# A state-space scan on Trainium2: each step of 1024 columns scanned as two of 512, and ScalarE's zero column left out

## The chip, the cores and the metric

The kernel runs on one core of a Trainium2 chip. The metric is the device time of one execution in microseconds (us), the median of three runs: 2613.99 us for the kernel before (2613.43 to 2616.7).

## What is computed

Four sublayers, each followed by a residual addition and a layer norm, on x of shape 8 x 512 x 256 (batch, time, features), all in fp32: a Mamba block, a mixture of 8 experts (top 1), a second Mamba block, and a feed-forward layer with butterfly matrices. The change lies in the two Mamba blocks. Cut to its core, each of them is:

```
xz = x @ in_proj_w.T ; x, z = split(xz)
u = silu(causal_conv(x) + bias)                       # 512 channels
dt_low, B, C = split(u @ x_proj_w.T)                  # 16 states
delta = softplus(dt_low @ dt_proj_w.T + dt_proj_b)
dA = exp(delta[..., None] * A)                        # A = -exp(A_log)
dBu = delta[..., None] * B * u[..., None]
h = 0
for t in time:                                        # 512 steps of time
    h = dA[t] * h + dBu[t]                            # per batch, channel and state
    y[t] = sum over states of h * C[t]
out = ((y + u * D) * silu(z)) @ out_proj_w.T
```

## The kernel before, in words

The recurrence over time is done by VectorE's scan instruction, which walks along the free dimension and keeps `state = data0 * state + data1`. Time (L = 512) lies in the free dimension. The 128 partitions hold 32 channels for each of 4 groups of states. One batch has 4 chunks of 128 channels (`C`), each chunk 2 pairs of states per group (`PAIRS`), and each pair 4 sets of 32 channels (`Q`): 32 steps a batch (`STEPS`), 8 batches, 2 Mamba blocks, 512 steps in all. One step treats two states for 128 partitions: 2 x 512 columns.

A step goes through five engines, each with its own written order, tied by semaphores that count steps:

- GpSimd, `input_terms` (L586): dBu of the step, `du_rep` times the rows of B, into `dbu`, a ring of 6 buffers in SBUF.
- ScalarE, `decays` (L830, L832): dA of the step, the exponential of `delta_rep` times a per-partition factor, one activation for each of the two states, into `ring`, 2 buffers of 2 x 512 columns in PSUM. It starts when the step two back has been read out (`prod_made`), or, where GpSimd reads out, scanned (`scan_done`).
- VectorE, `scan` (L1380): one scan over the 1024 columns. Both states share it, so the second must start from zero: ScalarE writes a zero into the first decay of the second state (L830), and the exponential of that state begins at column 1. The result goes back into `ring`, or, in one step of four (`by_pool`, step number mod 4 is 1), into `dbu`.
- VectorE, `read_out` (L1390): result times the rows of C, into `prod`; GpSimd does it (L598) in the one step of four.
- TensorE, `state_sum` (L1147): sums the products over the states.

Into this row of steps each engine has further work of the batch woven, at step numbers that stand in tables: ScalarE copies and activates the projections and the convolution of the next batch and applies SiLU, Exp and Ln to it (L771, L776, L795, L799, L808); VectorE multiplies by the gate (L1397), adds the residual (L1406) and takes the statistics of the norm (L1439). SP's queue refills `delta_rep` and `du_rep` by DMA, held by the counts of decays and terms (`spread_chunk`). VectorE waits for the decays (`dA_ready`) and the terms (`dbu_made`) ahead of the scan. In the routing of the experts VectorE also scans, over 256 and over 8 columns (L1547, L1556).

Of the kernel before, what the change touches and what calls it, by code (L numbers as in the profile page):

```python
# [5 lines left out]
ALU = mybir.AluOpType  # L6
ACT = mybir.ActivationFunctionType
# [9 lines left out]
def build(nc, hbm, out):  # L17
    P = 128
    B, L, D = hbm["L0_x"].shape
# [23 lines left out]
    with ctx:  # L43
        def sb(name, shape, dt=FP32):
            return ctx.enter_context(nc.sbuf_tensor(name, shape, dt))

        def sem(name):
            return ctx.enter_context(nc.semaphore(name))
# [8 lines left out]
        zero_col = sb("zero_col", [P, 1])  # L57
# [30 lines left out]
        DBU = 6  # L88
# [3 lines left out]
        with ExitStack() as own:  # L92
            def sb1(name, shape, dt=FP32):
                return own.enter_context(nc.sbuf_tensor(name, shape, dt))
# [6 lines left out]
            delta_rep = sb1("delta_rep", [P, 2, Q, L])  # L101
# [4 lines left out]
            dbu = sb1("dbu", [P, DBU, 2, L])  # L106
# [66 lines left out]
        ring = ctx.enter_context(nc.psum_tensor("ring", [P, 2, 2, L], FP32))  # L173
# [31 lines left out]
        dA_ready, dbu_made, scan_done = sem("dA_ready"), sem("dbu_made"), sem("scan_done")  # L205
# [42 lines left out]
        def flat(t):  # L248
            return t.rearrange("p n l -> p (n l)")
# [4 lines left out]
        def is_last(b):  # L254
# [8 lines left out]
                     out=(21, 21, 23, 23))  # L263
# [16 lines left out]
        def by_pool(t):  # L280
            return t % Q in POOL_READ
# [9 lines left out]
        def by_dma(g, c):  # L291

            return c > 0 or g % B > 0

        def spread_count(g, c):
            n = C * g + c
            return sum(by_dma(*divmod(m, C)) for m in range(n + 1) if m % 2 == n % 2)
# [4 lines left out]
        def dve_reads(t):  # L302
            return sum(not by_pool(i) for i in range(t + 1))
# [420 lines left out]
        def _(act):  # L724
# [85 lines left out]
            def spread_delta(g, i):  # L810

                act.wait_ge(rep_ps, 2 * Q * (g // B) + 2 * i + 1)
                nc.scalar.activation(delta_rep[:, 0, i, :], spread_bank(i, 0), ACT.Copy).then_inc(delta_copied, 1)

            def decays(g, s):

                c, j, q = s // (PAIRS * Q), s // Q % PAIRS, s % Q
                if by_dma(g, c):
                    act.wait_ge(rep_loaded[c % 2], 32 * Q * spread_count(g, c))
                else:  # L820
                    if j == 0:
                        spread_delta(g, q)
                    act.wait_ge(delta_copied, Q * (g // B) + q + 1)
                t = STEPS * g + s - 2
                if t >= 0:
                    if by_pool(t):
                        act.wait_ge(scan_done, t + 1)
                    else:
                        act.wait_ge(prod_made, dve_reads(t))
                nc.scalar.activation(ring[:, s % 2, 1, 0:1], zero_col[:, :], ACT.Copy)  # L830
                for i in range(2):
                    a = nc.scalar.activation(ring[:, s % 2, i, i:L], delta_rep[:, c % 2, q, i:L], ACT.Exp,  # L832
                                             scale=a_neg[:, c, q, 2 * j + i:2 * j + i + 1])
                a.then_inc(dA_ready, 1)

# [8 lines left out]
            def mamba(lay):  # L844
# [23 lines left out]
                for b in range(B):  # L868
                    g = b + lay * B
                    for s in range(STEPS):  # L870
                        decays(g, s)
                        for c in range(C):
                            if s == ACT_AT["z"][c]:
# [499 lines left out]
        def _(dve):  # L1373
            def scan(g, s):

                dve.wait_ge(dA_ready, STEPS * g + s + 1)
                dve.wait_ge(dbu_made, STEPS * g + s + 1)
                t = STEPS * g + s
                decay, term = flat(ring[:, s % 2, :, :]), flat(dbu[:, t % DBU, :, :])
                nc.vector.tensor_tensor_scan(out=term if by_pool(t) else decay, data0=decay, data1=term, initial=0.0,  # L1380
                                             op0=ALU.mult, op1=ALU.add).then_inc(scan_done, 1)

            def read_out(g, s):

# [68 lines left out]
            def mamba(lay):  # L1453
# [25 lines left out]
                for b in range(B):  # L1479
                    g = b + lay * B  # L1480
                    for s in range(STEPS):
                        scan(g, s)
                        if not by_pool(s):
                            read_out(g, s)
                        for c in range(C):
                            if s == DVE_AT["gate"][c]:
                                if c < C - 1:
                                    gate(g, c)
                                elif b:
                                    gate(g - 1, c)  # L1490
                        if b:
                            for h in range(2):
                                if s == DVE_AT["res"][h]:
                                    residual(b - 1, g - 1, h)
                            if s == DVE_AT["stats"]:
                                dve.wait_ge(res_done, 2 * g)
                                ge(dve, norm_done, norm_no("mamba", lay, b - 1))
                                norm_stats(b - 1, norm_no("mamba", lay, b - 1))
                        if lay and s == DVE_AT["expert"] and b + EARLY < B:
                            add_expert(b + EARLY)  # L1500
                            dve.wait_ge(norm_done, norm_no("expert", 0, b + EARLY))
                            norm_stats(b + EARLY, norm_no("expert", 0, b + EARLY))
# [219 lines left out]
```

## Time and profile before

| | |
|---|---|
| median of 3 runs | 2613.99 us |
| the profiled execution | 2614.12 us |
| its span | 2612.4 us |
| VectorE (DVE) busy | 1912.5 us, 73% |
| GpSimd (POOL) busy | 1878.4 us, 72% |
| TensorE (PE) busy | 1857.6 us, 71% |
| ScalarE (ACT) busy | 1315.6 us, 50% |
| granted TensorE clock, mean | 0.827 |

The span is what the trace covers, and busy time is the sum of the instructions' listed times on an engine; consecutive instructions can overlap a little at their ends, so a listed time can be longer than the distance to the next start. Rows of a timeline have: start in us, length in us, engine, line of the kernel, operation, output and inputs, shapes, count of merged instructions, and in brackets the idle time of that engine before, with what ended it. Rows of waits have: who waited for whom, us in total, times, longest us. Rows of groups have: line, engine, operation, names, shapes, count, then busy us and mean ns, then idle before it. Rows of stretches have: the stretch, its length, and for each engine its busy us with the number of instructions, then the granted clock, the DMA share and GB/s.

### The profile page before, as it was taken

What the parts mean: (1) busy time and instruction counts of PE and PEld (TensorE: products, weight loads), DVE (VectorE), ACT (ScalarE), POOL (GpSimd) and SP (SyncE); (2) the same over time, 40 slices, a digit from 0 to 9 for tenths busy, and PEclk for the clock granted to TensorE, in tenths of its full rate; (3) what the DMA queues carried; (4) which work ended last, traced back from release to release, by engine and by line L of the source; (5) the groups of instructions that cost most, each with busy time, mean ns of one, the idle gap of its engine ahead of it and who ended that gap; (6) DMA issues with size and microseconds to landing.
All of it is one profiled execution on the core that took longest, in us unless ns stands there. A gap on an engine that the chain in (4) does not pass through costs nothing. (4 is left out here: it accounts for less than half of the span.)

```text
span 2612.4 us, 27799 instructions
## 1 busy us (share of the span) xinstructions
PE 1857.6 (71%) x8664; PEld 900.3 (34%) x8664; DVE 1912.5 (73%) x1495; ACT 1315.6 (50%) x2450; POOL 1878.4 (72%) x1018
## 2 busy tenths in 40 slices
PE   6756767667685380999996747576756767448997
PEld 2212222222221160888883211222212222115765
DVE  4999999999999924000034999999999999992222
ACT  4757667575665420222233565656656667442121
POOL 3899999999999905980003889999999999980000
PEclk8888878888787665999997878787887878778999
DMA  6563534635345134786543435445354543612000
GB/s 173 166 153 98 129 100 104 153 93 128 101 110 147 47 123 166 255 304 196 188 145 106 109 86 137 103 101 134 77 146 106 129 112 85 152 41 77 33 32 24
DMA packets 194528, 318.06 MB, mean 122 GB/s; under 512 B 32210, under 2 KB 83794, under 8 KB 192099
## 3 DMA queue, kind: packets, MB, share of 16 engines
q1 hardware_dynamic: 188162, 289.28, 41.7%
q0 software_dynamic: 6240, 27.27, 2.9%
q8 instruction: 60, 0.98, 0.2%
q14 instruction: 66, 0.53, 0.1%
HBM read 251.99 MB, written 56.10 MB: 118 GB/s over the span
## 5 line engine op out<-in xcount | busy, mean ns | idle before, releaser
L586 POOL TENSOR_TENSOR dbu<-du_rep,rows_bc 128x1024 f32<-128x1024 f32 x512 | 1196.3, 2363 | 91.1 <-DVE du_rep L1434 45.7
L1380 DVE TENSOR_TENSOR_SCAN ring<-ring,dbu 128x1024 f32<-128x1024 f32 x384 | 876.5, 2283 | 9.4 <-ACT ring L832 9.4
L832 ACT ACTIVATE ring<-delta_rep,a_neg 128x512 f32<-128x512 f32 (+1 forms) x1024 | 658.1, 674 | 0.4
L1147 PE MATMUL y<-prod,stack 128*32 128x512 f32 x2048 | 354.9, 828 | 184.0 <-DVE prod L1390 109.2
L1390 DVE TENSOR_TENSOR prod<-ring,rows_bc 128x1024 f32<-128x1024 f32 x384 | 470.2, 1224 | 13.2
L830 ACT ACTIVATE ring<-zero_col 128x1 f32<-128x1 f32 x512 | 87.6, 171 | 637.2 <-DVE prod L1390 583.1
L598 POOL TENSOR_TENSOR prod<-dbu,rows_bc 128x1024 f32<-128x1024 f32 x128 | 301.6, 2356 | 38.4 <-DVE dbu L1380 38.3
L1380 DVE TENSOR_TENSOR_SCAN dbu<-ring,dbu 128x1024 f32<-128x1024 f32 x128 | 291.9, 2280 | 30.9 <-ACT ring L832 30.9
L1143 PE MATMUL y<-u,skip 32*32 32x512 f32 x512 | 100.0, 863 | 266.6 <-DVE prod L1390 253.0
L1588 DVE TENSOR_TENSOR yt<-pj,b 128x512 f32<-128x512 f32 x23 | 15.9, 692 | 330.3 <-PE pj L1273 330.3
L1147 PEld LDWEIGHTS y<-prod,stack 128*32 128x32 f32 x2048 | 67.7, 136 | 444.5 <-issue 267.4
L1080 PE MATMUL pj<-xs,taps 32*32 32x509 f32 (+3 forms) x1792 | 200.2, 589 | 7.6 <-ACT xs L764 7.6
L541 POOL TENSOR_SCALAR ve<-mv 128x4 f32<-128x4 f32 x32 | 7.3, 227 | 274.3 <-DVE mv L1443 273.1
L664 POOL DMA_INDIRECT yg<-y_sorted,dest x32 | 31.9, 998 | 216.9 <-DMA y_sorted<-yt 208.3
L1106 PE MATMUL pj<-xT,w_in 128*128 128x512 f32 x256 | 143.0, 711 | 44.6 <-ACT yz L804 40.7
L1273 PE MATMUL pj<-w,hid 128*128 128x256 f32 x736 | 162.7, 380 | 0.0
L1273 PEld LDWEIGHTS pj<-w,hid 128*128 128x128 f32 x736 | 138.6, 191 | 17.4
L1096 PE MATMUL pj<-xd_row,w_dt 16*128 16x512 f32 (+1 forms) x112 | 87.4, 920 | 77.8 <-ACT delta L790 48.1
L1069 PE MATMUL pj<-xT,w_in 128*128 128x512 f32 x224 | 115.7, 665 | 34.2 <-ACT xT L728 34.2
L1653 DVE TENSOR_TENSOR x<-x,pj 128x512 f32 x16 | 11.0, 688 | 160.0 <-PE pj L1352 160.0
L1143 PEld LDWEIGHTS y<-u,skip 32*32 32x32 f32 x512 | 11.6, 121 | 325.8 <-DVE prod L1390 287.6
L928 ACT ACTIVATE hid<-ring,b 128x256 f32<-128x256 f32 x92 | 38.5, 470 | 168.8 <-PE ring L1260 168.8
(190 smaller groups left out, 2670.4 us busy)
## 6 DMA issues: line engine op xcount, KB each, us to landing
delta_rep<-chunk_scratch SPq DMA_DIRECT2D x248, 256.0 KB, 4.5
du_rep<-chunk_scratch SPq DMA_DIRECT2D x248, 256.0 KB, 7.2
w<-in_W SPq DMA_DIRECT2D x46, 1024.0 KB, 5.7
rows_bc<-xdbl_scratch SPq DMA_DIRECT2D x256, 128.0 KB, 2.9
chunk_scratch<-delta SPq DMA_DIRECT2D x62, 256.0 KB, 2.3
chunk_scratch<-du SPq DMA_DIRECT2D x62, 256.0 KB, 2.8
bf_w<-in_up_w POOLq DMA_DIRECT2D x7, 1024.0 KB, 7.0
bf_w<-in_down_w POOLq DMA_DIRECT2D x7, 1024.0 KB, 8.5
```

The costliest lines, as they stand in the source:

```text
L586: nc.gpsimd.tensor_tensor(out=dbu[:, t % DBU, :, :], in0=du_rep[:, c % 2, i:i + 1, :].broadcast_to([P, 2, L]), in1=rows_bc[:, 0, 2 * j:2 * ...
L598: nc.gpsimd.tensor_tensor(out=prod[:, t % PRODS, :, :], in0=dbu[:, t % DBU, :, :], in1=rows_bc[:, 1, 2 * j:2 * j + 2, :], op=ALU.mult).the ...
L830: nc.scalar.activation(ring[:, s % 2, 1, 0:1], zero_col[:, :], ACT.Copy)
L832: a = nc.scalar.activation(ring[:, s % 2, i, i:L], delta_rep[:, c % 2, q, i:L], ACT.Exp, scale=a_neg[:, c, q, 2 * j + i:2 * j + i + 1])
L1069: i = nc.tensor.matmul(pj[:, c % 2, :], w_in[:, k, c * P:(c + 1) * P], xT[:, k, :], start=(k == 0), stop=(k == K - 1))
L1080: i = nc.tensor.matmul(pj[rows, c % 2, k:L], taps[rows, c, PAD - k, :], xs[rows, c % 2, 0:L - k], start=(k == 0), stop=(k == PAD), tile_po ...
L1106: i = nc.tensor.matmul(pj[:, c % 2, :], w_in[:, k, DI + c * P:DI + (c + 1) * P], xT[:, k, :], start=(k == 0), stop=(k == K - 1))
L1143: nc.tensor.matmul(y[rows, c % 2, :], skip[rows, c, :], half(u, g)[rows, c, :], start=True, stop=False, tile_position=(DL * q, DL * q))
L1147: m = nc.tensor.matmul(y[DL * q:DL * (q + 1), c % 2, :], stack[:, :], prod[:, (Q * n + q) % PRODS, i, :], start=False, stop=(j == PAIRS - ...
L1273: m = nc.tensor.matmul(banks[6 + s][:, r * D:(r + 1) * D], hid[:, f, r * P:(r + 1) * P], w2[:, s, f, :], start=(f == 0), stop=(f == FB - 1))
L1380: nc.vector.tensor_tensor_scan(out=term if by_pool(t) else decay, data0=decay, data1=term, initial=0.0, op0=ALU.mult, op1=ALU.add).then_in ...
L1390: nc.vector.tensor_tensor(out=prod[:, s % PRODS, :, :], in0=ring[:, s % 2, :, :], in1=rows_bc[:, 1, 2 * j:2 * j + 2, :], op=ALU.mult).then ...
```

## The change

In `decays` ScalarE no longer writes the zero column, and the second state's exponential covers all 512 columns. In `scan` VectorE issues two scans of 512 columns for one of 1024, each from the initial value zero; the signal `scan_done` comes with the second. Both waits stay ahead of the first.

```diff
@@ -827,9 +827,8 @@
                         act.wait_ge(scan_done, t + 1)
                     else:
                         act.wait_ge(prod_made, dve_reads(t))
-                nc.scalar.activation(ring[:, s % 2, 1, 0:1], zero_col[:, :], ACT.Copy)
                 for i in range(2):
-                    a = nc.scalar.activation(ring[:, s % 2, i, i:L], delta_rep[:, c % 2, q, i:L], ACT.Exp,
+                    a = nc.scalar.activation(ring[:, s % 2, i, :], delta_rep[:, c % 2, q, :], ACT.Exp,
                                              scale=a_neg[:, c, q, 2 * j + i:2 * j + i + 1])
                 a.then_inc(dA_ready, 1)
 
@@ -1376,9 +1375,11 @@
                 dve.wait_ge(dA_ready, STEPS * g + s + 1)
                 dve.wait_ge(dbu_made, STEPS * g + s + 1)
                 t = STEPS * g + s
-                decay, term = flat(ring[:, s % 2, :, :]), flat(dbu[:, t % DBU, :, :])
-                nc.vector.tensor_tensor_scan(out=term if by_pool(t) else decay, data0=decay, data1=term, initial=0.0,
-                                             op0=ALU.mult, op1=ALU.add).then_inc(scan_done, 1)
+                for i in range(2):
+                    decay, term = ring[:, s % 2, i, :], dbu[:, t % DBU, i, :]
+                    h = nc.vector.tensor_tensor_scan(out=term if by_pool(t) else decay, data0=decay, data1=term,
+                                                     initial=0.0, op0=ALU.mult, op1=ALU.add)
+                h.then_inc(scan_done, 1)
```

## Rows read from the trace of the kernel before

**Rows 1.** Stretches: the two scan stages.

```profile
57.00:925.00 868.00, 571.60 (x2784) 183.47 (x2784) 836.34 (x549) 548.35 (x1015) 816.18 (x400) 0.80 0.46 115
...
1445.00:2355.00 910.00, 577.77 (x2800) 183.86 (x2792) 887.42 (x601) 555.73 (x1031) 847.75 (x435) 0.80 0.44 108
```

**Rows 2.** All waits of VectorE from 57 to 925 us.

```profile
DVE dbu L1380 <- ACT ring L832: 21.4, 8, 3.0
DVE ring L1380 <- ACT ring L832: 3.4, 7, 1.0
```

**Rows 3.** All waits of VectorE from 1445 to 2355 us.

```profile
DVE dbu L1380 <- ACT ring L832: 9.5, 4, 3.0
DVE ring L1380 <- ACT ring L832: 6.0, 8, 2.3
```

**Rows 4.** The longest wait of GpSimd from 57 to 925 us.

```profile
POOL prod L598 <- DVE dbu L1380: 17.3, 10, 7.7
```

**Rows 5.** Groups of instructions over the whole span: the scans.

```profile
L1380 DVE TENSOR_TENSOR_SCAN ring<-ring,dbu 128x1024 f32<-128x1024 f32 x384 | 876.5, 2283 | 9.4 <-ACT ring L832 9.4
...
L1380 DVE TENSOR_TENSOR_SCAN dbu<-ring,dbu 128x1024 f32<-128x1024 f32 x128 | 291.9, 2280 | 30.9 <-ACT ring L832 30.9
```

**Rows 6.** Timeline of VectorE in the middle of the first scan stage.

```profile
449.87 2.29 DVE L1380 TENSOR_TENSOR_SCAN ring<-ring,dbu 128x1024 f32<-128x1024 f32 x1
452.19 1.22 DVE L1390 TENSOR_TENSOR prod<-ring,rows_bc 128x1024 f32<-128x1024 f32 x1
...
453.93 2.28 DVE L1380 TENSOR_TENSOR_SCAN dbu<-ring,dbu 128x1024 f32<-128x1024 f32 x1
456.13 2.27 DVE L1380 TENSOR_TENSOR_SCAN ring<-ring,dbu 128x1024 f32<-128x1024 f32 x1
...
464.12 2.30 DVE L1380 TENSOR_TENSOR_SCAN ring<-ring,dbu 128x1024 f32<-128x1024 f32 x1 [0.41 <-ACT ring L832]
```

**Rows 7.** The two short scans of the routing: source lines, min/median/max ns.

```profile
L1547 DVE TENSOR_TENSOR_SCAN cum<-restart,tot x1: 691/691/691, 984.6 to 984.6; 128x256 f32<-128x256 f32 x1
...
L1556 DVE TENSOR_TENSOR_SCAN end_tile<-ones,n_tiles x1: 174/174/174, 986.0 to 986.0; 128x8 f32<-128x8 f32 x1
```

**Rows 8.** Four statistics in a row on VectorE: timeline, and their source line.

```profile
473.83 1.40 DVE L1439 BATCH_NORM_STATS2 stats<-x 128x6 f32<-128x256 f32 x4
...
L1439 DVE BATCH_NORM_STATS2 stats<-x x128: 407/409/428, 254.9 to 2603.7; 128x6 f32<-128x256 f32 x96, 128x6 f32 x32
```

**Rows 9.** Timeline: ScalarE ahead of a long wait, and VectorE's scan behind it.

```profile
430.32 0.17 ACT L830 ACTIVATE ring<-zero_col 128x1 f32<-128x1 f32 x1 [1.45 <-DVE prod L1390]
430.43 1.28 ACT L832 ACTIVATE ring<-delta_rep,a_neg 128x512 f32<-128x512 f32 x2
...
435.55 1.91 ACT L776 ACTIVATE u<-u 128x2048 f32<-128x2048 f32 x1
...
437.36 0.16 ACT L830 ACTIVATE ring<-zero_col 128x1 f32<-128x1 f32 x1
...
437.52 1.28 ACT L832 ACT_TABLE_LOAD   x1
438.82 1.30 ACT L832 ACTIVATE ring<-delta_rep,a_neg 128x512 f32<-128x512 f32 x2
...
440.15 2.29 DVE L1380 TENSOR_TENSOR_SCAN dbu<-ring,dbu 128x1024 f32<-128x1024 f32 x1 [3.00 <-ACT ring L832]
```

**Rows 10.** The stretch of that chain, ScalarE alone: busy, clock, DMA share, GB/s.

```profile
430.30:440.10 9.80, 9.70 (x12) 0.83 0.85 189
```

**Rows 11.** Timeline of ScalarE ahead of the short wait at 464.12.

```profile
461.33 0.15 ACT L830 ACTIVATE ring<-zero_col 128x1 f32<-128x1 f32 x1
461.49 1.28 ACT L832 ACT_TABLE_LOAD   x1
```

**Rows 12.** Timeline of ScalarE at the start of the last layer.

```profile
2372.24 1.28 ACT L984 ACT_TABLE_LOAD   x1
2374.36 0.69 ACT L984 ACTIVATE f_hid<-ring,gelu_b 128x512 f32<-128x512 f32 x1 [0.84 <-PE ring L1339]
```

## The prediction

> **What bounds the kernel now.** I read the stretches first. In the two scan stages (57 to 925 and 1445 to 2355 us, together 1778 of the 2612.4 us) VectorE is busy 836.3 of 868 and 887.4 of 910 us, GpSimd 816.2 and 847.8, ScalarE and TensorE under two thirds [rows 1]. Between and behind them TensorE sets the pace, and the change touches nothing there. So the question is what VectorE costs per step, and whether GpSimd, nearly as full, could be the true limit. The waits answer that. Inside the two stages VectorE waits for ScalarE's decays and for nothing else: 21.4 + 9.5 = 30.9 us in 12 waits ahead of scans that write `dbu`, 3.4 + 6.0 = 9.4 us in 15 ahead of scans that write `ring` [rows 2, 3]. No row there has VectorE waiting for GpSimd, while GpSimd waits for VectorE (17.3 us in the first stage) [rows 4]. VectorE is the bound there, with 27 interruptions by ScalarE that sum to 40.3 us.
>
> The step itself is in VectorE's timeline. Start to start, a scan (2.29) is followed by its own product after 2.32 us (449.87 to 452.19), since the product waits for the scan. A scan whose successor needs nothing from it is followed after 2.20 us (453.93 to 456.13): the successor starts 0.08 us before the scan is listed as finished [rows 6]. I went through the timeline of both stages: 384 pairs of the first kind have 2.29 to 2.34, 114 of the second kind 2.19 to 2.21. The mean scan is 2283 ns into `ring` and 2280 ns into `dbu` [rows 5].
>
> **The change part by part.**
>
> 1. *One scan of 1024 columns becomes two of 512, 512 times.* The price of a scan of another length is in the routing, where VectorE scans 256 columns in 0.69 us (691 ns by its source line) and 8 columns in 0.17 (174 ns) [rows 7]. Slope from 8 to 256: 517/248 = 2.085 ns a column; from 256 to 1024: (2283 - 691)/768 = 2.073. So a scan of 512 takes 691 + 256 x 2.08 = 1223 ns, and two are listed with 2.45 us instead of 2.28. VectorE's busy time should therefore rise by about 512 x 0.163 = 83 us. That is not the price: what counts is start to start. The first of the two has a successor that needs nothing from it, so it occupies 2.20 - 512 x 2.08/1000 = 1.135 us, and the second runs its full 1.223 us to the product. Together 2.358 for 2.283: **+0.07 us a step** (0.064 with the steeper slope, 0.076 with the flatter one). In steps whose state goes to `dbu` it is the same sum with the overlap at the other end. The first of the pair carries no signal to a semaphore and the second no wait. Does that alter the fixed part? Four statistics of 256 columns, where only the last signals, are listed 1.40 us from first start to last end at 0.41 each (L1439): three pitches of 0.33, again 0.08 less than the listed time, and no less than that [rows 8]. So I take 0.07, on VectorE's path in every step: 512 x 0.07 = **+35.8 us**. Bounds: 0 (the fixed part vanishes) and 0.157 (no overlap: 691 - 256 x 2.085), that is 0 and +80 us. I take the value near the low middle because it comes from the very instruction with the very kind of successor.
>
> What of it could lie beside other work? Only the 40.3 us in which VectorE waits anyway.
>
> 2. *The zero column goes.* ScalarE issues 512 fewer instructions of 0.17 us, but they overlap their neighbours: the exponential starts 0.11 us after the zero when ScalarE was idle (430.32 to 430.43), and behind a long activation the zero ran in that one's tail: the activation ends at 435.55 + 1.91 = 437.46, the zero starts 437.36, and the table load 437.52, so only about 0.05 us lies on the path [rows 9]. In a step in which VectorE doesn't wait for the decays this is worth nothing, as ScalarE is idle over a third of the time [rows 1]. In a wait of VectorE it counts. The 3.00 us wait at 440.15 is a chain on ScalarE without a gap from 430.32: decays, table load, SiLU of z, bias, SiLU of u, zero, table load, decays, end 440.12; ScalarE is busy 9.70 of the 9.80 us [rows 9, 10]. It loses 0.11 + 0.05, about 0.15 us. The 0.41 us wait at 464.12 [rows 6] has the same form behind the logarithm: the zero in that one's tail at 461.33, the table load at 461.49 [rows 11], and one more zero a step earlier; also about 0.15 us. The exponentials over 512 columns instead of 511 add one column in 0.64 us, nothing.
>
> 3. *What VectorE's longer steps do to those waits.* Each chain is released by VectorE (the product or scan two steps back), and two scans lie between that release and the wait, so VectorE arrives 2 x 0.07 = 0.14 us later. Each of the 27 waits shrinks by 0.15 + 0.14 = 0.29 us. By the timeline they are alike from batch to batch: the ten of 3.00 become 2.71, the twelve of 0.40 become 0.11, two of 0.48 become 0.19, and three single ones (1.00, 1.24, 2.34) lose the same: 27 x 0.29 = **-7.8 us**.
>
> 4. *Other waits that could be new.* The change adds no wait; the two that stood ahead of the scan now stand ahead of the first half, and behind them only that step's second half and product. GpSimd gets a scan's buffer back 0.07 us later a step; it already waits for VectorE [rows 4], so it waits longer and VectorE not at all. The DMA that refill `delta_rep` and `du_rep` wait on counts of decays and terms that come later by the same shift as their readers. Removing the zero changes what carries the wait on the product: the first exponential. At the start of the last layer a table load runs at 2372.24, before the activation behind it was released by PE at 2374.36 [rows 12], so a load can pass a wait. In the decays the zero now stands between wait and load; without it, 32 loads of 1.28 us may move ahead of their wait. In the chain of 437 to 440 that brings nothing, because ScalarE came there without idling [rows 10].
>
> Sum: 35.8 - 7.8 = +28.0 us. The profiled execution took 2614.12 us (span 2612.4 and 1.7 around it), the median of the three runs is 2613.99, so both give **2642 us**, +1.1%.
>
> **A rule of the Trainium skill.** The row shows a successor starting 0.08 us before a scan's listed end [rows 6]. The Trainium skill, "VectorE: DVE Perf Modes", section "The DRAIN you can't avoid", says that the next operation doesn't start until the pipe is empty, with or without a semaphore, and then that one which isn't held starts earlier. By its first half alone the full fixed part would be paid, which is rival B below. The section on the TRN2 errata of that page of the Trainium skill has many small tiles paying a per-instruction cost that one large tile pays once; with its figure of 58 cycles at 0.96 GHz an estimate by it is 60 ns, or 31 us over 512 steps. The sum above stands on the rows alone.
>
> **The rivals.**
>
> B, *no overlap between the halves*: both are scans of one state register and the second may start only when the first has drained. Then c, the added time per step, is 0.157 us. For it: a product waiting for its scan does start 0.03 us after its end [rows 6]. Against: the 114 scan-after-scan pairs at 2.20. Price: 512 x 0.157 = 80.4; the waits shrink by 0.15 + 0.31 = 0.46 us each, the twelve small ones by no more than 0.40: 11.7. Net +68.7, 2683 us.
>
> C, *the loads pass their waits*: ScalarE's chains lose up to another 1.28 us. From the waits left in 3.: ten of 2.71 lose 1.28 (12.8), twelve lose their last 0.11 (1.3), two their 0.19 (0.4), the single ones 0.71, 0.95 and 1.28 (2.9): 17.4 in all. Net +10.6, 2625 us. Against: the chain in [rows 9, 10] has no idle time in which a load could be hidden.
>
> D, *not slower*: the fixed part of a VectorE instruction belongs to the wait and the signal, and a pair that has neither between its halves pays it once. Then c = 0, and ScalarE's 0.15 us in 27 waits is all that is left: -4.1, 2610 us. It decides below c = 0.009 us: the net is 512c - 27 x (0.15 + 2c) = 458c - 4.05. Against: the unsignalled statistics [rows 8].
>
> E, *the addition is hidden*: GpSimd is the real limit, and VectorE's 0.07 falls into time that it would wait anyway; 2610 to 2615 us. For it: GpSimd is busy 94% of the scan stages [rows 1]. Against: it waits for VectorE, never the reverse [rows 2 to 4].
>
> **How the numbers follow.** Forecast (A) 0.80, B 0.07, C 0.04, D 0.04, E 0.03, and 0.02 for something else. A's own range, by c from 0.064 to 0.076 and waits that shrink by 0.15 to 0.4 us, is 2636 to 2651. The range 2625 to 2656 takes in A with some margin for c up to 0.10, and the edge of C; left out are B, D and E, 14 to 16 in 100. This kernel's measurement can tell about 0.2% (5.2 us) from no change. Slower by more than that: A, B, C, 0.91 and half of the rest, 0.92. Within: E and most of D, 0.06. Faster: 0.02.
>
> **What would show it.** Two scans of about 1.22 us, the second starting 1.13 to 1.14 us after the first; first scan to product 2.39 instead of 2.32. VectorE's busy time up by 83 us while the span grows by 28. Waits of VectorE on `ring` of 2.7 us where they were 3.00, and 0.1 where they were 0.40. No instruction at the place of L830 on ScalarE, busy there down 512 x 0.17 = 87 us with the time not following. Wrong would be: a pitch of 1.22 between the halves (B), 1.07 (D), a table load that starts while ScalarE still waits and large waits of 1.4 us (C), or a row in which VectorE waits for GpSimd (E). The expert stage and the last layer should keep their lengths; a shift there would be outside the argument.

## The result and the profile after

The changed kernel takes 2625.08 us (median of 5 runs, 2623.83 to 2630.05) beside 2614.48 for the kernel before (2613.43 to 2617.9): a ratio of 1.004, interval 1.0026 to 1.0055. It is slower, as forecast, but by 10.6 us (7 to 14 by the interval) where 28 were forecast; the time lies at the lower edge of the range. The profiled execution has a span of 2622.6 us, 10.2 more than before.

The busy times of the changed kernel, from the page of its profile:

```profile
PE 1847.0 (70%) x8664; PEld 895.3 (34%) x8664; DVE 1933.4 (74%) x2007; ACT 1270.5 (48%) x1938; POOL 1879.0 (72%) x1018
```

512 instructions more on VectorE, 512 fewer on ScalarE. VectorE's busy time rose by 20.9 us (1912.5 to 1933.4), ScalarE's fell by 45.1. The prediction had 83 and 87, because it (and the explanation of the columns ahead of it) took a busy time for the sum of listed times; where instructions overlap, the page counts the stretch once. The groups show it: 768 halves of 1211 ns would be 930 us, and the row has 894.9.

The groups that answer to [rows 5], the columns as there:

```profile
L831 ACT ACTIVATE ring<-delta_rep,a_neg 128x512 f32<-128x512 f32 x1024 | 664.0, 682 | 689.4 <-DVE prod L1391 623.9
L1380 DVE TENSOR_TENSOR_SCAN ring<-ring,dbu 128x512 f32<-128x512 f32 x768 | 894.9, 1211 | 1.5 <-ACT ring L831 1.4
...
L1380 DVE TENSOR_TENSOR_SCAN dbu<-ring,dbu 128x512 f32<-128x512 f32 x256 | 297.8, 1204 | 28.2 <-ACT ring L831 28.2
```

The timeline of VectorE around the same step as in [rows 6, 9] (two halves stand in one row, x2, with the length of both):

```profile
427.36 2.33 DVE L1380 TENSOR_TENSOR_SCAN dbu<-ring,dbu 128x512 f32<-128x512 f32 x2
429.60 2.32 DVE L1380 TENSOR_TENSOR_SCAN ring<-ring,dbu 128x512 f32<-128x512 f32 x2
431.96 1.22 DVE L1391 TENSOR_TENSOR prod<-ring,rows_bc 128x1024 f32<-128x1024 f32 x1
433.10 2.34 DVE L1380 TENSOR_TENSOR_SCAN ring<-ring,dbu 128x512 f32<-128x512 f32 x2
435.47 1.22 DVE L1391 TENSOR_TENSOR prod<-ring,rows_bc 128x1024 f32<-128x1024 f32 x1
...
442.96 2.34 DVE L1380 TENSOR_TENSOR_SCAN dbu<-ring,dbu 128x512 f32<-128x512 f32 x2 [2.76 <-ACT ring L831]
```

From a step's first scan to its product it is now 2.37 us (433.10 to 435.47) where it was 2.32, and from a pair that nobody waits for to the next scan 2.24 (427.36 to 429.60) where it was 2.20. Unrounded over all 384 and 114 cases the means went from 2.317 to 2.365 and from 2.198 to 2.245: c = **0.048 us a step**, not 0.07. The large wait is 2.76, not 3.00.

VectorE's waits on the decays, over the whole span, before 30.9 and 9.4 us in 27 times:

```profile
DVE dbu L1380 <- ACT ring L831: 28.2, 12, 2.9
...
DVE ring L1380 <- ACT ring L831: 1.4, 3, 0.5
```

So 29.6 us in 15 waits: the twelve short ones of 0.40 us are gone (one is left in the trace with 0.12, too short to be listed). ScalarE's chain ahead of the large one, now without its zeros:

```profile
433.28 1.30 ACT L831 ACTIVATE ring<-delta_rep,a_neg 128x512 f32<-128x512 f32 x2 [1.59 <-DVE prod L1391]
...
438.41 1.91 ACT L776 ACTIVATE u<-u 128x2048 f32<-128x2048 f32 x1
440.34 1.28 ACT L831 ACT_TABLE_LOAD   x1
441.63 2.52 ACT L831 ACTIVATE ring<-delta_rep,a_neg 128x512 f32<-128x512 f32 x4
```

The whole difference, 10.2 us of span, can be counted from the distances between starts on VectorE in the two scan stages: +24.6 for the second scan (512 x 0.048); -10.6 for less waiting on ScalarE; -0.9 because a scan that no longer waits behind a residual addition overlaps its end again; -2.9 in 16 row additions of the second stage (below). Before, between and behind the stages the two traces differ by less than half a microsecond each.

### The profile page after: what moved, and what is told of

The parts are those of the page before. It is cut to its first block and busy times, and to the rows that moved or that the text cites. A ratio compares the mean times of both kernels' runs of the same rounds, so it can differ in the third digit from the quotient of the medians.

```text
span 2622.6 us, 27799 instructions
## 1 busy us (share of the span) xinstructions
PE 1847.0 (70%) x8664; PEld 895.3 (34%) x8664; DVE 1933.4 (74%) x2007; ACT 1270.5 (48%) x1938; POOL 1879.0 (72%) x1018
## 5 line engine op out<-in xcount | busy, mean ns | idle before, releaser
L831 ACT ACTIVATE ring<-delta_rep,a_neg 128x512 f32<-128x512 f32 x1024 | 664.0, 682 | 689.4 <-DVE prod L1391 623.9
L1380 DVE TENSOR_TENSOR_SCAN ring<-ring,dbu 128x512 f32<-128x512 f32 x768 | 894.9, 1211 | 1.5 <-ACT ring L831 1.4
L1146 PE MATMUL y<-prod,stack 128*32 128x512 f32 x2048 | 348.3, 814 | 179.1 <-DVE prod L1391 135.5
L1380 DVE TENSOR_TENSOR_SCAN dbu<-ring,dbu 128x512 f32<-128x512 f32 x256 | 297.8, 1204 | 28.2 <-ACT ring L831 28.2
L1105 PE MATMUL pj<-xT,w_in 128*128 128x512 f32 x256 | 139.2, 694 | 43.1 <-ACT yz L804 38.9
L1120 PE MATMUL pj<-w_out,yz 128*128 128x256 f32 x512 | 118.9, 392 | 1.6 <-DVE yz L1398 1.6
```

The costliest lines, as they stand in the source:

```text
L831: a = nc.scalar.activation(ring[:, s % 2, i, :], delta_rep[:, c % 2, q, :], ACT.Exp, scale=a_neg[:, c, q, 2 * j + i:2 * j + i + 1])
L1105: i = nc.tensor.matmul(pj[:, c % 2, :], w_in[:, k, DI + c * P:DI + (c + 1) * P], xT[:, k, :], start=(k == 0), stop=(k == K - 1))
L1120: m = nc.tensor.matmul(pj[:, i // 2, (i % 2) * D:(i % 2 + 1) * D], half(yz, g)[:, c, i * P:(i + 1) * P], w_out[:, c, :], start=(c == 0), s ...
L1146: m = nc.tensor.matmul(y[DL * q:DL * (q + 1), c % 2, :], stack[:, :], prod[:, (Q * n + q) % PRODS, i, :], start=False, stop=(j == PAIRS - ...
L1380: h = nc.vector.tensor_tensor_scan(out=term if by_pool(t) else decay, data0=decay, data1=term, initial=0.0, op0=ALU.mult, op1=ALU.add)
```

## The experiments

The theory after the result: the second scan costs 0.048 us, a part of the waits on ScalarE shrinks, and nothing else. The rivals: another fixed cost that the overlap hides, ScalarE's writes into PSUM disturbing the scan, and GpSimd as the true bound.

**VectorE's part alone.** The kernel before with this:

```diff
-                decay, term = flat(ring[:, s % 2, :, :]), flat(dbu[:, t % DBU, :, :])
-                nc.vector.tensor_tensor_scan(out=term if by_pool(t) else decay, data0=decay, data1=term, initial=0.0,
-                                             op0=ALU.mult, op1=ALU.add).then_inc(scan_done, 1)
+                for i in range(2):
+                    decay, term = ring[:, s % 2, i, :], dbu[:, t % DBU, i, :]
+                    h = nc.vector.tensor_tensor_scan(...)
+                h.then_inc(scan_done, 1)
```

> The kernel before with VectorE's part of the change alone: two scans of 512, ScalarE still writes its zero column and starts the second exponential at column 1. Theory: the second scan costs 0.048 us a step start to start (2.365 instead of 2.317 us from a step's first scan to its product in the trace of the changed kernel), 512 x 0.048 = 24.6 us, and VectorE's 27 waits on ScalarE shrink by only 2 x 0.048 = 0.10 us each (2.6 us): +22 us against before, about 2636 us, large waits of 2.90 us instead of 2.76. Rival (ScalarE's zero was worth nothing): the same 2625 us as the changed kernel, with the waits at 2.76.

Measured: 2631.36 us, ratio 1.0057 (1.0044 to 1.0071) to the kernel before at 2615.3 in the same comparison: +16.1 us. Its waits on the decays:

```profile
DVE dbu L1381 <- ACT ring L832: 29.7, 12, 2.9
...
DVE ring L1381 <- ACT ring L832: 3.9, 14, 1.0
```

The large waits are 2.90 as expected (3.00 - 2 x 0.048), so the zero column is worth something, and the rival falls. But the short waits went from 0.40 to 0.175, more than two times 0.048: their chain on ScalarE has no idle time back to the step at 450, and four scans of VectorE lie beside it, not two (0.19 of the 0.225 us). Waiting fell by 6.7 us in all, not by 2.6, and the row additions took 3.8 us less: 14.1 us from the two stages. In the profiled execution another 3.3 us lie outside them; their cause stays open.

**ScalarE's part alone.** The kernel before with this:

```diff
-                nc.scalar.activation(ring[:, s % 2, 1, 0:1], zero_col[:, :], ACT.Copy)
-                    a = nc.scalar.activation(ring[:, s % 2, i, i:L], delta_rep[:, c % 2, q, i:L], ACT.Exp,
+                    a = nc.scalar.activation(ring[:, s % 2, i, :], delta_rep[:, c % 2, q, :], ACT.Exp,
```

> ScalarE's part alone: no zero column, both exponentials over 512 columns, one scan over 1024 columns as before. The second state is then not started from zero; that reset is left out. Theory: only the chains of ScalarE that VectorE waits for gain, 0.15 us in each of 27 waits: -4 us, about 2610 us, large waits of 2.85 us. Rival (table loads move ahead of the wait that the zero used to carry): large waits of 1.6 us and 2593 us.

Measured: 2607.81 us, ratio 0.9965 (0.9953 to 0.9977): -7.5 us.

```profile
439.31 2.29 DVE L1379 TENSOR_TENSOR_SCAN dbu<-ring,dbu 128x1024 f32<-128x1024 f32 x1 [2.86 <-ACT ring L831]
...
DVE dbu L1379 <- ACT ring L831: 29.3, 12, 2.9
...
DVE ring L1379 <- ACT ring L831: 3.1, 5, 1.0
```

The large wait is 2.86 as expected, 0.14 less than before. No table load moved ahead of its wait: here and in the changed kernel each of the 32 starts 0.02 us behind the end of the activation in front of it. Of the fifteen waits ahead of `ring` five are still listed; the other ten are 0.08 to 0.09 us in the trace, too short for the list. So the short waits lost 0.32 us and not 0.15: their chain holds zeros at four steps in a row, not at two. The two parts add up to +8.6 us, and the whole change costs 10.6, which the intervals don't tell apart.

**Four scans a step.** The changed kernel with `range(4)` over quarters of 256 columns, each from zero.

```diff
-                for i in range(2):
-                    decay, term = ring[:, s % 2, i, :], dbu[:, t % DBU, i, :]
+                for i in range(4):
+                    part = slice(i % 2 * L // 2, (i % 2 + 1) * L // 2)
+                    decay, term = ring[:, s % 2, i // 2, part], dbu[:, t % DBU, i // 2, part]
```

> The changed kernel with four scans of 256 columns a step, each from zero; the state is not carried from one half of the time to the other, that part of the recurrence is left out. Theory: every scan more costs 0.048 us on VectorE's path, 3 x 0.048 = 0.144 a step, 73.7 us; the zero gives 4, the waits shrink by 0.29 more each where they are long enough (7): +63 us against before, about 2677 us, first scan to product 2.46 us. Rival (0.07 a scan, as the prediction took it): 0.21 a step, 107.5 - 4 - 10: +93 us, 2707 us.

Measured: 2668.06 us, ratio 1.0197 (1.0182 to 1.0213): +52.8 us.

```profile
448.11 2.43 DVE L1381 TENSOR_TENSOR_SCAN ring<-ring,dbu 128x256 f32<-128x256 f32 x4
450.57 1.23 DVE L1392 TENSOR_TENSOR prod<-ring,rows_bc 128x1024 f32<-128x1024 f32 x1
```

From first scan to product 2.46 us (448.11 to 450.57): 2.32 + 3 x 0.048, as the theory has it; 2.53 would have been the old price. Counted on VectorE: +73.7 for the scans, -14.3 waiting (26.0 us left), -0.9, and -4.3 in the row additions make 54.2. The price of a scan came as expected; the 10 us by which the kernel is faster than the +63 expected are more of the waits and the row additions.

**The scans by themselves.** Ahead of everything, with ScalarE and TensorE standing still:

```diff
+            def scans(out, first, second, n, width, follow):
+                V.tensor_tensor(out=prod[:, 6, :, :], in0=y[:, :, :], in1=dbu[:, 5, :, :], op=ALU.mult)
+                for k in range(n):
+                    part = slice(k * width, (k + 1) * width)
+                    i = V.tensor_tensor_scan(out=out[:, part], data0=first[:, part], data1=second[:, part],
+                                             initial=0.0, op0=ALU.mult, op1=ALU.add)
...
+            for out_, in_ in ((in_psum, in_psum), (out_sbuf, in_psum), (out_sbuf, in_sbuf)):
+                for width in (2048, 1024, 512, 256):
```

> The kernel before with a measurement ahead of everything on VectorE, while ScalarE and TensorE stand still: a product, then 2048 columns of scans that share no data (1 x 2048, 2 x 1024, 4 x 512, 8 x 256), then a product; decays and result both in PSUM, decays in PSUM and result in SBUF, both in SBUF. Its time says nothing; TensorE waits for the end of the measurement. Theory (the 0.015 us belongs to the first scan behind an instruction of another kind): in PSUM a scan of 512 is followed after 1.130 us when it stands behind the product and after 1.115 when it stands behind a scan; 1024: 2.198 and 2.183. Rival (the 0.015 us comes from ScalarE writing into PSUM at the same time): 1.115 and 2.183 in every place. What a scan costs beyond its columns: 0.048 us start to start in all sizes by the theory; 0.064 by the slope that the prediction used.

Its timeline, with decays and result in PSUM (the terms lie in SBUF throughout): a row of scans, and the product behind it that doesn't need them.

```profile
25.33 4.42 DVE L1681 TENSOR_TENSOR_SCAN ring<-ring,dbu 128x2048 f32<-128x2048 f32 x1
29.66 1.21 DVE L1684 TENSOR_TENSOR prod<-dbu 128x1024 f32<-128x1024 f32 x1
...
38.80 4.47 DVE L1681 TENSOR_TENSOR_SCAN ring<-ring,dbu 128x1024 f32<-128x1024 f32 x2
43.18 1.21 DVE L1684 TENSOR_TENSOR prod<-dbu 128x1024 f32<-128x1024 f32 x1
...
52.42 4.57 DVE L1681 TENSOR_TENSOR_SCAN ring<-ring,dbu 128x512 f32<-128x512 f32 x4
56.89 1.21 DVE L1684 TENSOR_TENSOR prod<-dbu 128x1024 f32<-128x1024 f32 x1
...
66.32 4.76 DVE L1681 TENSOR_TENSOR_SCAN ring<-ring,dbu 128x256 f32<-128x256 f32 x8
70.99 1.21 DVE L1684 TENSOR_TENSOR prod<-dbu 128x1024 f32<-128x1024 f32 x1
```

The same 2048 columns take 4.33, 4.38, 4.47 and 4.67 us in 1, 2, 4 and 8 scans: 0.05 for one more, 0.09 for two more, 0.20 for four more, that is 0.048 each. Unrounded, a scan that follows a scan has 0.581, 1.115 and 2.181 us to the next start with 256, 512 and 1024 columns: 0.048 us and 2.083 ns a column. The first scan behind the product has 0.597, 1.130 and 2.197: 0.016 more, once. With the result in SBUF, or all operands in SBUF, the distances are the same within 0.003 us. ScalarE stood still, so its writes are not the cause; the rival falls. Nor is it being the first of a pair: in the changed kernel a first half behind another scan has 1.115 us (114 steps), one behind a product 1.130. Shown is that the 0.016 us goes with the product in front; why it arises was not tested.

**A signal for each half.** The changed kernel with ScalarE's signal after each exponential:

```diff
-                a.then_inc(dA_ready, 1)
+                    a.then_inc((first_ready, dA_ready)[i], 1)
...
-                dve.wait_ge(dA_ready, STEPS * g + s + 1)
+                dve.wait_ge(first_ready, STEPS * g + s + 1)
...
+                    if i:
+                        dve.wait_ge(dA_ready, STEPS * g + s + 1)
```

> The changed kernel, but ScalarE signals after each exponential and each half scan waits for its own. Theory (what remains of the loss is c = 0.048 us a step against waits on ScalarE): the first half may start 0.61 us sooner, the distance of the two exponentials, so the ten large waits fall from 2.76 to 2.15 us and those of 0.24 to 0.53 nearly vanish: -8 us against the changed kernel, about 2617 us. Rival (a wait between the halves costs VectorE time of its own, say 0.02 us a step, or the fixed part grows): no gain or a loss, 2625 us or more, and a distance of more than 1.13 us between the halves in steps that don't wait.

Measured: 2617.9 us, ratio 1.001 to the kernel before (1.0001 to 1.0019) at 2614.94; against the changed kernel's 2625.08, from another comparison, 7 us less.

```profile
DVE dbu L1383 <- ACT ring L832: 22.8, 10, 3.4
...
DVE ring L1383 <- POOL dbu L587: 0.4, 1, 0.4
```

Nine of the ten large waits are 2.15 us and the tenth, at 222 us, is 3.4; of the others two are left (0.11 and 0.41). The distance between the halves behind a product stays at 1.130 us with a wait between them: a wait that is already fulfilled costs nothing there.

**Two scans only where VectorE waits.** The kernel before with the halves, their signals and no zero column in three steps of 32:

```diff
+        SPLIT = (16, 17, 24)
...
-                nc.scalar.activation(ring[:, s % 2, 1, 0:1], zero_col[:, :], ACT.Copy)
+                if s not in SPLIT:
+                    nc.scalar.activation(ring[:, s % 2, 1, 0:1], zero_col[:, :], ACT.Copy)
...
+                    if s in SPLIT and i == 0:
+                        a.then_inc(first_ready, 1)
...
+                if s in SPLIT:
+                    dve.wait_ge(first_ready, len(SPLIT) * g + SPLIT.index(s) + 1)
```

> The kernel before, with the two half scans, no zero column and a signal for each half only in steps 16, 17 and 24 of each batch, where VectorE's waits on ScalarE lie. Theory: the scans cost 48 x 0.048 = 2.3 us; the ten waits of 3.00 shrink by 0.61 (half signal), 0.16 (two zeros) and 0.05 (the longer step 16) to 2.18, the fourteen of 0.40 and 0.48 vanish, the three others shrink by 0.65 each: 2.3 - 8.2 - 5.8 - 2.0 = -13.7 us, about 2601 us. Rival (such savings are given back later, since GpSimd is nearly full too and would become the bound): within 5 us of the kernel before, with VectorE waiting for GpSimd's terms.

Measured: 2600.67 us, ratio 0.9945 (0.9932 to 0.9959): -14.3 us, the first version with the whole recurrence that is faster than both (ScalarE's part alone leaves out the reset of the second state).

```profile
436.27 2.34 DVE L1390 TENSOR_TENSOR_SCAN dbu<-ring,dbu 128x512 f32<-128x512 f32 x2 [2.20 <-ACT ring L836]
...
DVE dbu L1390 <- ACT ring L836: 19.8, 9, 2.2
...
DVE ring L1397 <- ACT ring L836: 3.3, 2, 2.4
DVE dbu L1390 <- POOL dbu L588: 2.2, 1, 2.2
```

The large wait is 2.20 (2.18 expected). One of them, at 328 us, is put down to GpSimd's term; at 2.19 us it is no longer than the others, so it cost nothing. Counted in the trace, waiting ahead of the scans fell by 13.7 us and not by the 16.0 of the expectation, so its nearness to -14.3 is in part chance.

**The row additions moved to GpSimd.** In the second scan stage VectorE adds the experts' rows to x, 16 operations of 256 columns with both inputs in SBUF. Before and after the change:

```profile
1503.48 7.47 DVE L1615 SCALAR_TENSOR_TENSOR x<-yg,w_top,x 128x256 f32<-128x256 f32 x4
...
1502.91 7.36 POOL L586 TENSOR_TENSOR dbu<-du_rep,rows_bc 128x1024 f32<-128x1024 f32 x3
```

```profile
1511.44 6.72 DVE L1616 SCALAR_TENSOR_TENSOR x<-yg,w_top,x 128x256 f32<-128x256 f32 x4
...
L1616 DVE SCALAR_TENSOR_TENSOR x<-yg,w_top,x x32: 472/486/2598, 1398.6 to 1868.0; 128x256 f32<-128x256 f32 x32
```

Four of them last 7.47 or 6.72 us. In the trace of either kernel 15 of the 16 last from 1.2 to 2.6 us, and each of these ends 0.28 us behind the end of a GpSimd product; the one with no GpSimd instruction beside it takes 0.47, and so do the 16 that run ahead of the second scan stage while no GpSimd instruction runs (0.47 to 0.49). So they are not slow by themselves. The first of four waits for the rest of the GpSimd instruction that it meets: 2.09, 1.92, 2.20 and 2.30 us before, 1.33, 1.16, 1.21 and 1.85 in the changed kernel. That is the whole difference of 2.9 us. To take them away:

```diff
+                nc.gpsimd.tensor_tensor(
+                    out=yg[:, :, :], in0=yg[:, :, :], op=ALU.mult,
+                    in1=w_top[:, t].rearrange("p (t o) -> p t o", o=1).broadcast_to([P, TT, D])).then_inc(scaled, 1)
+                pool.wait_ge(scaled, e - EARLY + 1)
+                a = nc.gpsimd.tensor_tensor(out=x[:, t, :], in0=yg[:, :, :], in1=x[:, t, :], op=ALU.add)
...
-                            add_expert(b + EARLY)
+                            dve.wait_ge(gathered_added, b + EARLY + 1)
```

> As the kernel with three split steps, and in the second scan stage GpSimd does the four weighted additions of the experts' rows (two operations over 1024 columns each) that VectorE does as 16 operations over 256 columns. Theory: those operations read both inputs from SBUF and each waits for the end of GpSimd's running one (up to 2.58 us listed where 0.47 is usual); they take 33 to 36 us of VectorE's path in the second scan stage, and their phase against GpSimd explains the 2.9 us that differ between the kernel before and the changed one there. Taken away: at most -33 us; GpSimd gets 19 us more work and comes near to being the bound, so -20 to -33 us against the kernel with three split steps, 2568 to 2581 us. Rival (those operations are slow by themselves, or GpSimd becomes the bound by the whole 19 us and more): less than -10 us, and VectorE waiting for GpSimd's terms.

Measured: 2597.48 us, ratio 0.9942 (0.9928 to 0.9956), 3 us below the version with three split steps and not told apart from it. VectorE lost the 37.4 us that the operations had taken there, and its waits ahead of the scans of the second stage rose from 10.0 to 42.2 us:

```profile
DVE ring L1409 <- ACT ring L848: 18.2, 7, 4.1
DVE ring L1409 <- POOL dbu L588: 14.0, 7, 4.2
```

The expectation missed. The rival was right in its second half: GpSimd, now 854 us busy of 910 in that stage (841 with three split steps alone), becomes the bound where it is given more. Some of the waits listed under ScalarE are GpSimd's too. One of them, followed back through the engines:

```profile
1623.96 2.30 DVE L1409 TENSOR_TENSOR_SCAN ring<-ring,dbu 128x1024 f32<-128x1024 f32 x1 [3.53 <-ACT ring L848]
...
1622.06 0.59 ACT L796 ACTIVATE xd_row<-pj 33x512 f32<-33x512 f32 x1 [6.43 <-PE pj L1105]
...
1614.64 3.64 PE L1165 MATMUL y<-prod,stack 128*32 128x512 f32 x16 [8.57 <-POOL prod L600]
...
1602.91 9.29 POOL L588 TENSOR_TENSOR dbu<-du_rep,rows_bc 128x1024 f32<-128x1024 f32 x4
1612.14 2.35 POOL L600 TENSOR_TENSOR prod<-dbu,rows_bc 128x1024 f32<-128x1024 f32 x1
```

GpSimd works without a pause from 1584 to 1614 us, the additions among it, so its product at 1612 comes late. TensorE waits for that product ahead of the projection (L1105) that ScalarE needs, ScalarE's decays stand behind it in ScalarE's order, and VectorE waits for the decays. Over the stage TensorE's waits for GpSimd's products rose from 41.0 to 92.7 us. Whether another place for the additions in GpSimd's order would keep more of the gain was not tested.

## Why the prediction missed its size

- *The bound* was read rightly. VectorE's path sets both stages; its added time arrived in full, with no wait for GpSimd in the two stages of the changed kernel, and the part that vanished went into its waits on ScalarE, as forecast.
- *Term 1 failed in its size*: "it occupies 2.20 - 512 x 2.08/1000 = 1.135 us, and the second runs its full 1.223 us to the product". That makes 2.358 against 2.283, so 0.075, entered as 0.07. Measured are 1.125 for the first half (1.130 behind a product, 1.115 behind a scan) and 1.206 for the second, together 2.331: **0.048** (24.6 us, not 35.8). The larger error lies in the second half. Its 1.223 came from the scan of 256 columns in the routing, 0.691 us, which stands behind a copy. The scans by themselves have 0.687 to 0.689 us for 256 columns behind a product and 0.672 or 0.673 behind a scan. This 0.016 us goes with the instruction in front; a step pays it once, and paid it before as well, while the prediction charged it to the second half too. The rows held a hint: a scan behind a scan is listed with 2.27 us, one behind a product with 2.28 or 2.29 [rows 6].
- *Terms 2 and 3*: for the large waits the step holds. 3.00 became 2.76; with the measured c it is 3.00 - 0.15 - 0.10. The short ones had a longer chain behind them than was followed (four zeros and four scans), so they vanished instead of keeping 0.11. Waiting fell by 10.6 us, not 7.8.
- *Not in the prediction*: the row additions, 2.9 us by their phase against GpSimd. They took 36.5 us of VectorE's path in the second stage of the kernel before, 33.5 in the changed one, and 32.7, 34.2, 32.2, 32.5 and 37.4 in the five experiments ahead of the last that have a time, without anything changed in them. Another 0.9 us is the overlap behind residual additions. With these the distance from +28.0 to +10.2 us of span is whole: 11.2 in term 1, 2.8 in the waits, 2.9 and 0.9.
- *The rivals*: B (no overlap) is refuted by the halves' distance of 1.130 us. D (fixed part paid once) is refuted by the 0.048 us that each further scan cost. C (table loads passing their wait) gives 2625 us by its sum, almost the measured time, and is wrong: the large waits are 2.76 and not 1.4 us, and no load moved ahead of its wait. The agreement is chance, and so is it that the time still lies in the range, whose lower edge was C's. By its own terms A's range ends at 2649 us, not 2651. E is refuted for this change; the last experiment shows how near it was.
- *The rules of the Trainium skill*: "VectorE: DVE Perf Modes", section "The DRAIN you can't avoid", says that the next operation doesn't start until the pipe is empty, and then that one which isn't held starts earlier. These runs agree with the latter: the second half started 0.09 us before the listed end of the first (1.221 listed, 1.130 to the next start). The 58 cycles that the Trainium skill, "VectorE: DVE Perf Modes", has in its section on the TRN2 errata stand there for operands in SBUF; 60 ns is an estimate from them, and the scans by themselves measured 48 with all operands in SBUF, and 48 as well with decays and result in PSUM, as the kernel has them.
- *What was to be seen*: the busy times were forecast with +83 and -87 us and came out with +20.9 and -45.1, for the reason given with the page.

## What to carry to other kernels

Price a split instruction by the distance between starts, and take that distance from a neighbour with the same instruction in front, not only behind. A split costs a fixed amount every time and pays only where a consumer waits for its producer: split those steps alone, give each half its own signal, and leave the rest whole. When two engines are each busy over 90% of a stage, work moved from one to the other can come back as waiting: here 32 of the 37 us did.

## What the runs showed of the hardware that was not expected

- A scan on VectorE costs 2.083 ns a column and 0.048 us from start to start at 256, 512 and 1024 columns, with decays and result in PSUM and in SBUF alike; behind a product the first one costs 0.016 us more.
- A VectorE operation with two inputs in SBUF waits for GpSimd's running instruction: up to 2.6 us listed where it takes 0.47, while products (1.22 us) and scans (2.28 us) with one input in PSUM keep their length beside the same GpSimd instructions. The Trainium skill, "SBUF — State Buffer", section "Who interferes with whom", says that VectorE with two SBUF inputs contends with a GpSimd instruction that reads SBUF. The trace agrees: the GpSimd products beside these additions read SBUF, and 15 of the 16 additions end 0.28 us behind one of them.
- A fulfilled wait between the two half scans added nothing to their distance (1.130 us behind a product, with and without).
